# A first and a last order list on each engine around a steady software pipeline of graph layers

**Profile.** One profiled execution on the slowest core, in us unless ns is written; L12 is line 12 of the kernel. 1 busy time (PEld: TensorE's weight loads), 2 busy tenths in 40 slices (PEclk: granted clock), 3 DMA queues, 4 the chain that ended last, 5 costly groups with the idle time before them and its releaser, 6 DMA issues.

```text
span 1556.9 us, 37417 instructions
## 1 busy us (share of the span) xinstructions
PE 1512.5 (97%) x9768; PEld 1344.2 (86%) x9768; DVE 1393.3 (89%) x6035; ACT 1259.1 (81%) x3723; POOL 1302.1 (84%) x2707
## 2 busy tenths in 40 slices
PE   4899999999999999999999999999999999999996
PEld 3688888888888888888888988888888888889885
DVE  4699999999999999999999999999999999999985
ACT  2588888888888888888888888888888888888884
POOL 1588888888888888888888888888888888888873
PEclk8899999999999999999999999999999999999998
DMA  4011111111111111111111111111111111111100
GB/s 142 21 32 32 34 40 32 37 37 32 41 33 32 42 32 32 42 32 33 41 32 37 37 32 40 35 32 42 32 32 42 32 33 41 32 37 37 30 15 17
DMA packets 78752, 57.02 MB, mean 37 GB/s; under 512 B 9168, under 2 KB 78160, under 8 KB 78544
## 3 DMA queue, kind: packets, MB, share of 16 engines
q1 hardware_dynamic: 78544, 54.63, 11.5%
HBM read 37.82 MB, written 16.78 MB: 35 GB/s over the span
## 4 chain that ended last, share of the span: by engine, by line
PE 96%; DVE 2%; ACT 1%; POOL 1%; issue 0%; DMA 0%; SPq 0%; DVEq 0%; ACTq 0%; POOLq 0%
PE bank L955 87%; PE bank L1030 2%; PE bank L1003 2%; PE bank L1096 2%; PE bank L1114 1%; PE bank L1046 1%; PE bank L1051 1%; DMA w_raw<-w2t 0%; SPq L273 0%; DVE stats L725 0%; DVE sz_lo L883 0%; ACT w_hi L466 0%; DVE w_lo L645 0%; ACT sz_hi L599 0%; DVE prod L901 0%
## 5 line engine op out<-in xcount | busy, mean ns | idle before, releaser
L366 POOL TENSOR_TENSOR rstd<-mean_var,minus_half 128x1 f32<-128x1 f32 x640 | 348.2, 550 | 28.5 <-DVE mean_var L730 28.4
L511 ACT ACTIVATE h<-x,shift,rstd 128x256 f32<-128x256 f32 x384 | 229.8, 599 | 41.0 <-POOL shift L380 34.5
L955 PE MATMUL bank<-w_hi,h1t_hi 128*128 128x258 f32 (+1 forms) x512 | 184.7, 361 | 0.3 <-DVE h1t_lo L827 0.3
L422 POOL TENSOR_TENSOR x<-hop_max,x1b 128x256 f32<-128x256 f32 x128 | 94.7, 740 | 99.8 <-DVE hop_max L867 99.8
L955 PE MATMUL bank<-w_lo,h1t_hi 128*128 128x258 f32 (+1 forms) x512 | 175.2, 342 | 0.0
L955 PE MATMUL bank<-w_hi,h1t_lo 128*128 128x258 f32 (+1 forms) x512 | 173.5, 339 | 0.0
L725 DVE BATCH_NORM_STATS2 stats<-x 128x6 f32<-128x256 f32 x384 | 161.5, 421 | 1.7 <-POOL x L397 1.6
L397 POOL TENSOR_TENSOR x<-agg_relu,x_in 128x256 f32<-128x256 f32 x128 | 94.1, 735 | 81.7 <-ACT agg_relu L546 81.7
L955 PE MATMUL bank<-w_hi,sz_hi 128*128 128x256 f32 x512 | 153.5, 300 | 3.6 <-DVE sz_lo L883 3.6
L955 PE MATMUL bank<-w_hi,sz_lo 128*128 128x256 f32 x512 | 143.4, 280 | 0.0
L955 PE MATMUL bank<-w_lo,sz_hi 128*128 128x256 f32 x512 | 143.0, 279 | 0.0
(11 more groups left out here) (169 smaller groups left out, 6194.1 us busy)
## 6 DMA issues: line engine op xcount, KB each, us to landing
x_in<-x SPq DMA_DIRECT2D x128, 128.0 KB, 2.1
out<-y SPq DMA_DIRECT2D x128, 128.0 KB, 1.9
adj_t<-adj_tr SPq DMA_DIRECT2D x128, 64.0 KB, 1.9
adj_in<-adj SPq DMA_DIRECT2D x128, 64.0 KB, 1.8
w<-wk SPq DMA_DIRECT2D x3, 256.0 KB, 5.5
w<-w0t SPq DMA_DIRECT2D x2, 256.0 KB, 3.9
w_raw<-w2t SPq DMA_DIRECT2D x1, 512.0 KB, 5.8
w<-w1t SPq DMA_DIRECT2D x1, 512.0 KB, 7.2
```

The lines of the kernel that those rows point to most:

```text
L366: pool.tensor_tensor(r, mean_var[n][:, g.s, 1:2], minus_half[:], ALU.pow)\
L422: pool.tensor_tensor(x2[:, g.s, :], hop_max[:, g.s2, :], x1b[:, g.s2, :], ALU.add)\
L511: act.activation(dst, src, ACT.Relu, bias=shift[n][:, g.s:g.s + 1], scale=rstd[n][:, g.s:g.s + 1]).then_inc(done, 1)
L955: mm = pe.matmul(dst, a, b, start=start and i == 0, stop=stop and i == len(pairs) - 1, skip_group_check=not (start and stop))
```

**Timings so far.**

| | before |
|---|---|
| time, median of 3 runs | 1558.79 us (1557.55 to 1558.85) |
| profiled execution | 1558.75 us, span 1556.9 us |
| TensorE (PE) busy | 1512.5 us, 97% |
| VectorE (DVE) busy | 1393.3 us |
| GpSimd (POOL) busy | 1302.1 us |
| ScalarE (ACT) busy | 1259.1 us |
| chain that ended last | PE 96%, DVE 2%, ACT 1%, POOL 1% |

**Reference program.**

```python
# L0: aggregate by adjacency, concatenated dense product
deg = sum(adj, -1); agg = adj @ h / max(deg, eps); out = relu([h, agg] @ W.T)
# L1: attention matrix, then two hops with it
Xw = X @ Wv + bv; sj = Xw @ aw[:d]; si = Xw @ aw[d:]
a = A * exp(leaky_relu(sj + si + ab, 0.2)); T = a / (sum(a, -1) + 1e-12)
H = relu(X @ Wk[0] + (T @ X) @ Wk[1] + (T @ T @ X) @ Wk[2] + sum(bk))
# L2: two hypergraph convolutions with H = (adj != 0), relu and layernorm between
h = layer_norm(relu(conv(x, adj, W1, b1)), gamma, beta); out = conv(h, adj, W2, b2) + x
# L3: softmax gate over the nodes
q, k = split(X @ Wqk); agg = adj @ (k * mask); w = mask * sum(q * agg, -1) / 16
out = softmax(w, axis=1)[:, None] * (X @ Wv)
```

**Modification.** Each engine gets two explicit lists. `opening` gives (piece, graph) in the order in which the first pieces run; `closing` gives the last ones, the graph counted from the end. The step table runs between them: on TensorE and ScalarE it starts at step 4 and stops one step short of the number of graphs, on GpSimd it runs from 5, on VectorE from 6, on the load queue from 7. The one-time work on weights moves from the table into the opening. The pieces themselves, the semaphores, the buffers and the order inside the table are as they were.

```diff
-DEPTH = 11
-def run_steps(step, graphs):
-    for t in range(graphs + DEPTH):
-        step(t, t % SLOTS)
+def run_steps(step, graphs, opening, first, last, closing):
+    for piece, n in opening:
+        piece(Graph(n, n % SLOTS))
+    for t in range(first, graphs + last):
+        step(t, t % SLOTS)
+    for piece, n in closing:
+        piece(Graph(graphs + n, (graphs + n) % SLOTS))
...
+            opening = ((load, 0), (load_gates, 0), (load, 1), (load_hops, 0), (load, 2), (load_scores, 0),
+                (load_w2, 0), (load_rows, 0), (load, 3), (load_bias, 0), (load_v, 0), (load_w1, 0),
+                (load_qk, 0), (load, 4), (load_mask, 0), (load, 5), (load, 6))
             def step(t, k):
-                for piece, back in ((load_rows, 0), (load_scores, 0), (load_gates, 0), (load_w2, 0),
-                    (load_v, 0), (load_mask, 0), (load_hops, 0), (load_w1, 0), (load_bias, 0),
-                    (load_qk, 0), (store, 11), (load, 0)):
+                for piece, back in ((store, 11), (load, 0)):
...
-            run_steps(step, G)
+            run_steps(step, G, opening, 7, 2, closing)
...
         @block.tensor
+            opening = ((l0_transposes, 0), (l0_gates, 0), (l0_incidence, 0), (score_products, 0),
+                (l0_aggregate, 0), (l0_transposes, 1), (beta_product, 0), (h1_transposes, 0), (l0_gates, 1),
+                (l1_product2, 0), (l1_spread, 0), (l0_incidence, 1), (l0_aggregate, 1), (l1_products10, 0),
+                (l1_transpose, 0), (l1_hop1, 0), (l0_transposes, 2), (l1_hop2, 0), (score_weights, 0),
+                (h1_transposes, 1), (l0_incidence, 2), (l0_gates, 2), (l1_product2, 1), (l1_spread, 1),
+                (l0_aggregate, 2), (l1_products10, 1), (l0_transposes, 3), (l1_transpose, 1), (l1_hop1, 1),
+                (l1_hop2, 1))
+            closing = ((l2_smooth, -5), (h1_transposes, -3), (l0_gates, -2), (l3_spread, -8),
...
+                (l3_spread, -4), (l2_out, -2), (h3_transposes, -3), (l2_smooth_hidden, -1), (l3_products, -3),
+                (l3_aggregate, -3), (l2_out, -1), (l3_spread, -3), (h3_transposes, -2), (l3_products, -2),
+                (l3_aggregate, -2), (l3_spread, -2), (h3_transposes, -1), (l3_products, -1),
+                (l3_aggregate, -1), (l3_spread, -1))
             def step(t, k):
-                for piece, back in ((score_products, 0), (beta_product, 0), (score_weights, 0),
-                    (l2_smooth, 4), (h1_transposes, 2), (l0_gates, 1), (l3_spread, 7), (l1_product2, 2),
+                for piece, back in ((l2_smooth, 4), (h1_transposes, 2), (l0_gates, 1), (l3_spread, 7), (l1_product2, 2),
...
-            run_steps(step, G)
+            run_steps(step, G, opening, 4, -1, closing)
```

More of the change, by code:

```diff
@@ L333, in store @@
                 sp.dma_start(out[g.n], y[:, g.s2, :]).then_inc(y_stored[g.s2], 16)
+            opening = ((load, 0), (load_gates, 0), (load, 1), (load_hops, 0), (load, 2), (load_scores, 0),
+                (load_w2, 0), (load_rows, 0), (load, 3), (load_bias, 0), (load_v, 0), (load_w1, 0),
+                (load_qk, 0), (load, 4), (load_mask, 0), (load, 5), (load, 6))
+            closing = ((store, -9), (store, -8), (store, -7), (store, -6), (store, -5), (store, -4),
+                (store, -3), (store, -2), (store, -1))
             def step(t, k):
-                for piece, back in ((load_rows, 0), (load_scores, 0), (load_gates, 0), (load_w2, 0),
-                    (load_v, 0), (load_mask, 0), (load_hops, 0), (load_w1, 0), (load_bias, 0),
-                    (load_qk, 0), (store, 11), (load, 0)):
+                for piece, back in ((store, 11), (load, 0)):
                     if (g := in_flight(t, k, back, G)):
                         piece(g)
-            run_steps(step, G)
+            run_steps(step, G, opening, 7, 2, closing)
             for i in range(2):
@@ L448, in base_sum @@
                     .then_inc(base_done, 1)
+            opening = ((adj_lo_part, 0), (rstd0, 0), (edge_lo_part, 0), (degree_scale, 0), (shift0, 0),
+                (rstd0, 1), (degree_scale, 1), (shift0, 1), (x1_sum, 0), (rstd1, 0), (shift1, 0),
+                (edge_lo_part, 1), (adj_lo_part, 1), (rstd0, 2), (degree_scale, 2), (shift0, 2), (x1_sum, 1),
+                (rstd1, 1), (shift1, 1), (x1_bias, 0), (edge_lo_part, 2), (x1_bias, 1), (rstd0, 3),
+                (degree_scale, 3), (adj_lo_part, 2), (shift0, 3), (x2_sum, 0), (base_x, 0), (x1_sum, 2),
+                (rstd2, 0), (shift2, 0), (rstd1, 2), (shift1, 2), (edge_lo_part, 3), (x2_sum, 1), (rstd0, 4))
+            closing = ((x1_bias, -3), (hidden_scale, -6), (shift3, -7), (base_beta, -5), (adj_lo_part, -2),
+                (rstd2, -4), (base_h2, -5), (degree_scale, -1), (x1_sum, -2), (shift0, -1), (edge_lo_part, -1),
+                (rstd1, -2), (shift2, -4), (h3m_lo_part, -7), (shift1, -2), (base_sum, -5), (x2_sum, -3),
+                (base_x, -4), (rstd4, -5), (hidden_scale, -5), (base_beta, -4), (rstd2, -3), (shift2, -3),
+                (adj_lo_part, -1), (base_h2, -4), (rstd3, -6), (shift3, -6), (x1_bias, -2), (base_sum, -4),
+                (base_x, -3), (x1_sum, -1), (rstd4, -4), (hidden_scale, -4), (base_beta, -3), (rstd1, -1),
+                (shift1, -1), (x2_sum, -2), (h3m_lo_part, -6), (base_x, -2), (rstd2, -2), (shift2, -2),
+                (rstd3, -5), (x1_bias, -1), (shift3, -5), (rstd4, -3), (hidden_scale, -3), (base_h2, -3),
+                (rstd3, -4), (shift3, -4), (base_h2, -2), (base_sum, -3), (h3m_lo_part, -5), (x2_sum, -1),
+                (rstd2, -1), (shift2, -1), (base_beta, -2), (rstd4, -2), (base_x, -1), (h3m_lo_part, -4),
+                (base_sum, -2), (hidden_scale, -2), (rstd3, -3), (shift3, -3), (rstd4, -1), (hidden_scale, -1),
+                (base_h2, -1), (h3m_lo_part, -3), (rstd3, -2), (shift3, -2), (base_beta, -1),
+                (h3m_lo_part, -2), (base_sum, -1), (rstd3, -1), (shift3, -1), (h3m_lo_part, -1))
             def step(t, k):
@@ L456, in step @@
                         piece(g)
-            run_steps(step, G)
+            run_steps(step, G, opening, 5, 0, closing)
         @block.scalar
@@ L624, in softmax @@
                 act.activation(e_col[:], w_col[:], ACT.Exp, bias=neg_max[:]).then_inc(e_col_done, 1)
+            opening = ((adj_hi_copy, 0), (edge_columns, 0), (hi_gates, 0), (norm0, 0), (adj_hi_copy, 1),
+                (l0_copies, 0), (edge_scale, 0), (gb_copy, 0), (s_hi_copy, 0), (norm0, 1), (agg_scale, 0),
+                (hi_k2u, 0), (adj_hi_copy, 2), (l0_copies, 1), (hi_k10, 0), (norm1, 0), (edge_scale, 1),
+                (h1_hi, 0), (norm0, 2), (gb_copy, 1), (g2s_copy, 0), (hi_w1, 0), (scores, 0), (agg_scale, 1),
+                (s_hi_copy, 1), (transition, 0), (trans_copy, 0), (q1_copy, 0), (l0_copies, 2), (norm1, 1),
+                (edge_scale, 2), (h1_hi, 1), (s_hi_copy, 2), (gb_copy, 2), (g2s_copy, 1), (hi_w2, 0),
+                (scores, 1), (agg_scale, 2), (norm0, 3), (transition, 1), (adj_hi_copy, 3), (trans_copy, 1),
+                (l0_copies, 3), (q1_copy, 1), (norm1, 2), (norm2, 0), (hi_mv, 0), (sh_hi_copy, 0), (h1_hi, 2),
+                (edge_scale, 3), (gb_copy, 3), (g2s_copy, 2), (scores, 2), (s_hi_copy, 3), (agg_scale, 3))
@@ new lines, in _ @@
+            closing = ((transition, -3), (h3_hi, -7), (hidden_relu, -5), (trans_copy, -3), (norm0, -1),
+                (h3_mask, -7), (q1_copy, -3), (l0_copies, -1), (norm2, -4), (norm1, -2), (h1_hi, -2),
+                (sh_hi_copy, -4), (t_copy, -7), (adj_hi_copy, -1), (edge_scale, -1), (gb_copy, -1),
+                (g2s_copy, -2), (scores, -2), (norm2, -3), (sz_hi_copy, -5), (transition, -2),
+                (hidden_relu, -4), (trans_copy, -2), (norm3, -6), (agg_scale, -1), (sh_hi_copy, -3),
+                (s_hi_copy, -1), (q1_copy, -2), (softmax, -7), (h3_hi, -6), (h3_mask, -6), (norm1, -1),
+                (sz_hi_copy, -4), (h1_hi, -1), (hidden_relu, -3), (t_copy, -6), (g2s_copy, -1), (norm2, -2),
+                (norm3, -5), (sh_hi_copy, -2), (softmax, -6), (scores, -1), (h3_mask, -5), (transition, -1),
+                (h3_hi, -5), (trans_copy, -1), (q1_copy, -1), (sz_hi_copy, -3), (norm3, -4), (t_copy, -5),
+                (hidden_relu, -2), (softmax, -5), (norm2, -1), (h3_hi, -4), (h3_mask, -4), (sh_hi_copy, -1),
+                (t_copy, -4), (sz_hi_copy, -2), (hidden_relu, -1), (softmax, -4), (norm3, -3), (h3_mask, -3),
+                (h3_hi, -3), (sz_hi_copy, -1), (t_copy, -3), (norm3, -2), (h3_mask, -2), (softmax, -3),
+                (h3_hi, -2), (t_copy, -2), (norm3, -1), (softmax, -2), (h3_hi, -1), (h3_mask, -1),
+                (t_copy, -1), (softmax, -1))
@@ L626, in step @@
             def step(t, k):
-                for piece, back in ((hi_w1, 0), (hi_gates, 0), (hi_k2u, 0), (hi_w2, 0), (hi_k10, 0),
-                    (edge_columns, 0), (transition, 2), (norm0, 0), (trans_copy, 2), (h3_hi, 6),
```

(79 more changed lines are left out.)

**Estimate beforehand.** The prediction took TensorE to bound the middle, leaving gains only at the two ends. It summed 1558.8 - 13 (front) - 5 (end) = 1540.8 us and predicted 1541 us, range 1533 to 1549.

**After the run.** The kernel now needs 1.2% less time.

| | before | after |
|---|---|---|
| median | 1558.17 us (1557.42 to 1558.85, 4 runs) | 1540.03 us (1536.22 to 1541.24, 4 runs) |
| profiled execution | 1558.75 us, span 1556.9 | 1540.75 us, span 1538.9 |
| ratio | | 0.988, 95% interval 0.9861 to 0.9898 |

The account below looks back on a forecast made before the run.

Parts of the forecast that it names:

- TensorE bounds the middle: From 84 to 1500 us TensorE is busy for all 1416 us at clock 1.00, so nothing can be gained there.
- The way to a slower kernel: Steady table: another phase at the joint, 0.2 us wait per graph, adding 26 us, giving 1566 us; slower had chance 0.03.
- Front: Start of the kernel: graph 0 and layer 0 weights load first, layer 2 starts at about 49 us, 13 us gained.
- the first transposes were forecast at 9 us: Front, graph 0: some 3 us of issuing, 3.9 us for weights to land, 2 us for the split.
- TensorE was to wait for the score weights: Front: TensorE waits in order for these, with score and beta products between layer 0 and layer 1 of graph 0.
- Layer 1 was forecast at 24 to 25 us: Front: layer 1 of graph 0 starts then, 13 us earlier than before.
- The layer 1 chains of graphs 0 and 1: Front: two chains of about 12 us each follow one another before layer 2, with qk product and weight splits among them.
- End: Last 57 us, TensorE idle 14.3 us: closing packs the last graphs' independent pieces, last graph's chain remains; 5 us gained.

**Why the prediction was right, and which of its terms were off.**

**The main cause.** The kernel becomes 18.1 us faster (1558.17 to 1540.03) because graph 0 no longer waits for weights that it does not need yet, and because the weight work that used to stand ahead of it stands where no engine waits for it. Before, the input load of graph 0 stood on the queue behind 21 loads of weights and other one-time data and was issued at 11.71 us, and then VectorE did the statistics of graph 0 only behind 4.09 us of weight splits; TensorE's first transposes came at 27.58 us. The rows of the load queue, then of VectorE, before:

```profile
11.71 0.65 SPq L323 DMA_DIRECT2D x_in<-x  x1
```

```profile
20.39 4.09 DVE L645 TENSOR_TENSOR w_lo<-w,w_hi 128x1024 fp32r<-128x1024 f32 x4
...
24.71 0.43 DVE L725 BATCH_NORM_STATS2 stats<-x_in 128x6 f32<-128x256 f32 x1
```

After, that load is issued at 0.72 us and the transposes start at 7.47 us. Two edits are needed together. With the new load order alone the kernel took 1563.02 us against 1557.92, so 5.1 us more: TensorE still had its weight products first, and now waited longer for them. With the new lists on the compute engines, the closing included, but all weights loaded first it took 1554.87 against 1558.65, 3.8 us less: TensorE then had nothing to do until 24.11 us. With the new load order and the weight pieces moved to their new places in the old tables, graph pieces unmoved, it took 1545.28 against 1558.65: 13.4 us less. Where they go matters as much: in another placing, with some weight pieces ahead of statistics and splits that TensorE waits for, the kernel took 1557.62 against 1557.92, and TensorE's first piece of layer 1 came behind a wait of 4.09 us.

**TensorE bounds the middle, so only the ends can give: right.** It is busy 1398 of 1398 us there at clock 1.00 after, as 1416 of 1416 before. The way to a slower kernel, a wait of 0.2 us per graph from another phase at the joint, did not come: the steady table runs without a gap after either start, at 11.6 us per graph in both. The Trainium skill, in "Perfetto Trace Analysis", section "Optimization Strategy", says to look for the gaps on the contended engine within each regime of a kernel and to let what they wait for start sooner; the traces agree, 13.1 us of TensorE's idle time in the first 84 us are gone and none could go in the middle.

**Front, forecast as 13 us: right in kind, undersized.** With the opening lists alone the kernel took 1542.57 us against 1557.92, so the front is worth 15.4 us; in the traces graph 6 reaches layer 2 at 114.1 us instead of 129.3, 15.2 us earlier. By step: the first transposes were forecast at 9 us, from 3 us of issuing, 3.9 of landing and 2 of splitting, and came at 7.47; the layer 0 weights were issued from 2.10 us, ScalarE took them up at 5.78 us, and its split took 1.06 us. TensorE was to wait for the score weights; it did not, it was busy for 12.00 of the 12 us from 12 to 24 us. Layer 1 was forecast at 24 to 25 us and came at 22.70. The layer 1 chains of graphs 0 and 1 were taken as 24 us; they took 44.34 - 22.70 = 21.6 us with the qk product among them, so layer 2 began at 44.34 us and not at 49. That this lead of 17.7 us at graph 0 falls to 15.2 at graph 6 was not forecast. Half of the fall is in the first interval: from the layer 2 smoothing of graph 0 to that of graph 1 are 9.9 us before (62.03 to 71.89) and 11.2 us after (44.34 to 55.51), where the clock is 0.77 between 45 and 60 us.

**End, forecast as 5 us: oversized, the step that failed.** The closing lists alone gave 1556.5 us against 1557.92, 1.4 us, and beside the opening 2.5 us by medians, with overlapping intervals; TensorE's idle time in the last 57 us fell by 2.0 us, from 14.3 to 12.3. I had reasoned that the closing packs the independent pieces of the last graphs. It does: the last graph's layer 2 smoothing starts at 1509.62 us instead of 1528.38, a lead of 18.8 us where the steady part had 15.2. But from there to the end of the span are 29.3 us after and 28.5 before, so 0.8 us are given back. What remains is layer 3 of the last graphs one after the other. The chain that ended last, after (start us, us, what):

```profile
1527.72 0.34 PE bank L1209
...
1528.08 0.30 DVE neg_max L962
1528.40 0.47 ACT e_row L649 x2
1528.89 0.16 DVE e_inv L967
...
1529.40 0.48 DVE y L979
1529.88 0.42 DVE h3t_lo L944
...
1530.35 2.94 PE bank L1050 x6
1533.31 0.39 ACT t L645
...
1533.83 0.42 DVE prod L951
...
1534.57 0.34 PE bank L1209
```

From one gate transpose (L1209) to the next are 6.9 us, of which TensorE works 3.3 us (2.94 + 0.34); the rest are short steps on VectorE and ScalarE that each wait for the one before. Before, the same two transposes were 7.0 us apart (1545.45 and 1552.43 us). The pair of transposes ahead of these is 5.5 us apart (1522.18 to 1527.72), with 1.67 us for the same six pieces of TensorE that take 2.94 us here, where the clock is 0.74 from 1528 us on.

The graphs follow one another in part because they share a PSUM bank: in the code the transposes of a graph for layer 3 (`h3_transposes`) wait by semaphore until ScalarE has read the softmax row (`e_row`) of the graph before. The timeline after shows it at the last graph:

```profile
1526.83 0.60 ACT L538 ACTIVATE h<-x,shift,rstd 128x256 f32<-128x256 f32 x1
...
1529.01 0.41 PE L1191 MATMUL bank<-ident,h 128*128 128x128 f32 x2 [0.97 <-ACT e_row L649]
```

The input is ready at 1527.43 us (1526.83 + 0.60) and TensorE takes it at 1529.01, 1.6 us later, which is the most that this wait costs there. No order of the lists removes the semaphore; a second bank for these steps was not tried (the kernel has a use for all eight that it declares).

The two errors, 2.4 us too little in front and 2.5 to 3.6 us too much at the end, nearly cancel. That the forecast of 1541 us met 1540.03 so closely is luck; that most of the gain would come from the front is not.

**What is open.** Whether the order of the graph pieces within the opening is worth anything: the kernel with the opening lists took 15.4 us less than before, the one with only the weight pieces placed 13.4 us less, and the intervals of their ratios (0.9877 to 0.991 and 0.9901 to 0.9931) overlap. The traces can't settle it either: with the same opening lists graph 6 reached layer 2 at 109.2 us in one profiled execution and at 114.1 in another, and with the weight pieces alone at 116.3. Which engine's placing of the weight pieces matters most was not tried apart; the poor placing, which cost all of the gain, differed on three engines.

**What to carry to other kernels.**

In a kernel whose engines each run a fixed order, one-time setup work at the head of every order costs what the first tile waits for it; load the first tile and the weights of its first layer first, and put every other setup piece right behind the graph piece that the bound engine will wait for next. Setup pieces that stand too early on the helper engines can cost the whole lead: with the same load order and a start of TensorE at 9 us in both, one placing gave 1557.6 us and the other 1545.3. Expect little from reordering a drain (the last steps of the pipeline) whose last tiles go through one serial chain, here 1.4 to 2.5 us; count that chain first, and look which of its waits are on a shared buffer.

**What the runs showed that I had not expected.**

Two executions with the same opening can differ by 5 us at graph 6, and TensorE's clock has a part in it. The four runs after the change span 5.0 us (1536.22 to 1541.24 us), the four with the opening lists alone 5.4 us, while 22 runs of the kernel before span 3.2 us. An early start is not needed for it: the six runs with the new lists and the old load order, where TensorE starts at 24.11 us, span 5.0 us too. The fastest and the slowest run after the change have the highest and the lowest mean clock (0.997 and 0.992). With the opening lists alone it does not go so neatly: 0.997 gave 1541.72 us and 0.996 gave 1538.6. So the clock as the whole cause of the scatter is not shown.

In the profiled execution after the change the first stretch already differs from that with the opening lists alone: its first transposes start earlier, at 7.47 us against 8.02, but its layer 1 later, at 22.70 us against 19.04. That is 3.7 of the 4.9 us between their leads at graph 6. The lines of the profile after (first two) and with the opening lists alone (third):

```profile
11.80 0.63 PE L1050 MATMUL bank<-w_lo,h0t_hi 128*128 128x512 f32 x1
...
17.35 3.62 PE L1050 MATMUL bank<-w_raw,gamma_sb 128*128 128x256 f32 x8
```

```profile
15.38 1.89 PE L1048 MATMUL bank<-w_raw,gamma_sb 128*128 128x256 f32 x8
```

The same product took 3.62 us in the one profile and 1.89 us in the other. The clock column does not show this: it reads 1.00 from 9 to 25 us in the slower one and 0.96 in the faster. So here the durations tell the level, and the column does not. The Trainium skill, in "TensorE: Matmul & The Clock Gate", section "What's actually happening", says that there are only the two levels, 1.2 and 2.4 GHz, and that how many of the first matmuls run at the lower one differs from run to run of the same kernel. These two profiles, of kernels that differ only in their last steps, agree, with 3.62 against 1.89 us for the same product.

The second difference is later. The profile after shows the clock at 0.77 between 45 and 60 us; a matmul of 512 columns takes 0.63 us in part of that stretch, at the lower level of 1.2 GHz, and 0.39 to 0.40 us at 2.4 GHz:

```profile
44.34 0.71 PE L1050 MATMUL bank<-s_sums,h 128*128 128x128 f32 x4 [0.27 <-ACT h L538]
...
45.59 0.63 PE L1050 MATMUL bank<-w_lo,h0t_hi 128*128 128x512 f32 x1
...
51.09 0.40 PE L1050 MATMUL bank<-w_lo,h1t_hi 128*128 128x512 f32 x1
```

Before the fall TensorE had short waits in its layer 1 chains, 5.5 us in all from 25 to 45 us. In the profiled run of the kernel with the opening lists alone, which has the same order there, TensorE was idle for 4.6 us in the same 20, the clock was 1.00 from 45 to 60 us, and that run is the fastest of its kernel.
